# Six kinds of transfer issued from ScalarE's queue instead of the sync queue

### What is the reference?

```python
# x: (16, 112, 256), ctx: (16, 375, 256)
q = split_heads(layernorm(x) @ Wq.T + bq)
k = split_heads(ctx @ Wk.T + bk)
v = split_heads(ctx @ Wv.T + bv)
scores = (einsum('bhqd,bhkd->bhqk', q, k) * tau + delta) / sqrt(16)
x = x + merge_heads(softmax(scores) @ v) @ Wo.T + bo
# then: x = x + switchhead(layernorm(x)), 8 heads, 8 experts of width 128, 2 chosen
```

### What does the change do?

Loads of the context, of `x`, of the residual and of the value weights, the store of `x1`, and the six transfers that stack the queries are now in ScalarE's program, at fixed units of its step. The loads of sequence 0 stay on the sync queue, which keeps the stacking of the keys, the maxima and the store of `x2`. The value loads count on two semaphores in turn, and from the third on wait for an earlier value split.

```diff
@@ block.sync
             def step(b):
-                if has(b + 1):
-                    load_values(b + 1)
-                if has(b + 3):
-                    load_ctx(b + 3)
-                    load_x(b + 3)
                 if has(b):
                     maxima(b, 1)
                 if has(b + 2):
                     stack_k(b + 2, 0)
                 if has(b - 2):
                     store_x2(b - 2)
                 if has(b + 2):
                     stack_k(b + 2, 1)
-                    stack_q(b + 2)
-                if has(b - 1):
-                    store_x1(b - 1)
                 if has(b + 1):
                     maxima(b + 1, 0)
-                if has(b):
-                    load_residual(b)
@@ block.gpsimd
             def v_split(b):
-                pool.wait_ge(s["vst_in"], 16 * b + 16)
+                pool.wait_ge(s[f"vst_in{b % 2}"], 16 * (b // 2) + 16)
@@ block.scalar
+            def load_ctx(b):
+                act.wait_ge(s["c_lo"], b)
+                act.dma_start(cst[:], dr["ctxT"][b]).then_inc(s["ctx_in"], 16)
+            def load_x(b):
+                act.wait_ge(s["xn"], b)
+                act.dma_start(xin[:], dr["x"][b]).then_inc(s["x_in"], 16)
+            def load_residual(b):
+                if b:
+                    act.wait_ge(s["x2"], b)
+                    act.wait_ge(s["x1_out"], 16 * b)
+                act.dma_start(xb[:], dr["x"][b]).then_inc(s["xb_in"], 16)
+            def store_x1(b):
+                act.wait_ge(s["x1"], b + 1)
+                act.dma_start(dr["x1scr"][b], x1[:]).then_inc(s["x1_out"], 16)
+            def load_values(b):
+                if b >= 2:
+                    act.wait_ge(s["v_hi"], b - 1)
+                act.dma_start(t["v_full"][:, :, b * VCH:b * VCH + VCH], dr["vw"][:, :, b * VCH:b * VCH + VCH]).then_inc(s[f"vst_in{b % 2}"], 16)
+            def stack_q(b):
+                act.wait_ge(s["q_hi"], b + 1)
+                act.wait_ge(s["q_lo"], b + 1)
+                slot = qst[b % 3]
+                for half in range(2):
+                    for j, part in enumerate((qh, qh, ql)):
+                        r = 64 * half + DK * j
+                        act.dma_start(slot[r:r + DK, :, S * half:S * half + S].bitcast(F32), part[:, half].bitcast(F32)).then_inc(s["q_in"], 16)
@@ block.scalar, step(b), in unit u
                     if u == 1 and has(b + 2):
                         x_copy(b + 2)
+                    if u == 1 and has(b + 3):
+                        load_ctx(b + 3)
+                        load_x(b + 3)
+                    if u == 2 and has(b - 1):
+                        load_residual(b - 1)
                     if u == 2 and has(b - 1):
                         weighted_copy(b - 1)
+                    if u == 3 and has(b + 1):
+                        load_values(b + 1)
...
+                    if u == 7 and has(b + 2):
+                        stack_q(b + 2)
                     if u == 9 and has(b + 3):
                         c_high(b + 3)
+                    if u == 10 and has(b - 1):
+                        store_x1(b - 1)
```

More of the change, by code:

```diff
@@ L172, in cross_block @@
             "wk_in", "wq_in", "wv_in", "wo_in", "small_in", "w_hi", "w_lo", "d_q", "d_hi", "d_lo", "d_out", "tau", "consts", "keep", "zeros0", "zeros1", "zeros2", "v_ones", "fixed0", "fixed1", "fixed2", "blank",
-            "vst_in", "v_hi", "v_lo",
[1 row of a table added]
             "ctx_in", "x_in", "xb_in", "c_hi", "c_lo", "st", "mv", "ve", "rstd", "xn", "xb", "xT", "xt",
@@ L189, in _ @@
         def _(sp):
[L190 to L204, removed]
             def stack_k(b, half):
@@ L227, in fixed_rows @@
                     sp.dma_start(qst[b][r:r + 2, :, S * half:S * half + S].bitcast(F32), spread(dscr[2:4, 0, 0:S], 1, HALF)).then_inc(s[f"fixed{b}"], 16)
[L229 to L236, removed]
             def maxima(b, n):
@@ L248, in store_x2 @@
                 sp.dma_start(dr["x2scr"][b], x2s[:].bitcast(F32)).then_inc(s["x2_out"], 16)
[L250 to L255, removed]
-            def step(b):
-                if has(b + 1):
-                    load_values(b + 1)
-                if has(b + 3):
-                    load_ctx(b + 3)
-                    load_x(b + 3)
+            def step(b):
                 if has(b):
@@ L270, in step @@
                     stack_k(b + 2, 1)
-                    stack_q(b + 2)
-                if has(b - 1):
-                    store_x1(b - 1)
                 if has(b + 1):
                     maxima(b + 1, 0)
-                if has(b):
-                    load_residual(b)
-            load_ctx(0)
+            sp.dma_start(cst[:], dr["ctxT"][0]).then_inc(s["ctx_in"], 16)
             sp.dma_start(flat(w_full["wk"]), dr["wk"]).then_inc(s["wk_in"], 16)
-            load_x(0)
+            sp.dma_start(xin[:], dr["x"][0]).then_inc(s["x_in"], 16)
             for o, a in ((d_in, dr["delta"]), (bk[:], dr["bk"]), (bq[:], dr["bq"]), (tau4[:], spread(dr["tau"], 0, 128)),
```

### What does the profiler show before the change?

The page is one execution under the profiler, slowest core; times in us unless marked ns, Lnnn a source line. Parts: engine busy times, 40 slices in busy tenths (PEclk is TensorE's granted clock), DMA queues, the critical chain, the costliest instruction groups (busy, mean ns, idle before and its releaser), DMA issues. The chain is left out here.

```text
span 1272.5 us, 21926 instructions
## 1 busy us (share of the span) xinstructions
PE 1121.5 (88%) x7682; PEld 967.3 (76%) x7682; DVE 913.5 (72%) x2016; ACT 458.6 (36%) x1128; POOL 193.8 (15%) x177
## 2 busy tenths in 40 slices
PE   3677878878877699999999999999979999999998
PEld 2566767767765487788888879998967888888887
DVE  4565665666753569978878865656558898898896
ACT  2143444444433232322222223434434344344343
POOL 5032322322321220000000002343302000000000
PEclk9797998998987799999999999989979999999999
DMA  6676677766750701101100014557566656766653
GB/s 125 119 116 130 120 118 138 118 131 121 121 100 23 244 25 34 48 25 47 33 25 34 21 32 137 148 143 211 147 213 209 221 198 217 231 219 208 220 200 107
DMA packets 169911, 161.63 MB, mean 127 GB/s; under 512 B 61132, under 2 KB 162208, under 8 KB 169824
## 3 DMA queue, kind: packets, MB, share of 16 engines
q1 hardware_dynamic: 169824, 160.50, 49.1%
HBM read 113.71 MB, written 22.53 MB: 107 GB/s over the span
## 5 line engine op out<-in xcount | busy, mean ns | idle before, releaser
L1542 PE MATMUL ps<-c_ow,c_wh 128*128 (+1 forms) x896 | 319.4, 401 | 12.6 <-DVE c_wl L1497 12.6
L1543 PE MATMUL ps<-c_ow,c_wl 128*128 (+1 forms) x896 | 252.6, 282 | 0.0
L1154 DVE SCALAR_TENSOR_TENSOR b_acc<-ps,b_gate,b_acc 128x128 f32<-128x128 f32 x672 | 184.6, 343 | 55.1 <-ACT b_acc L1039 54.1
L1542 PEld LDWEIGHTS ps<-c_ow,c_wh 128*128 128x128 f32 x896 | 170.2, 190 | 55.9 <-issue 11.3
L1481 ACT CAST c_wh<-ps 128x512 fp32r<-128x512 f32 x224 | 131.3, 587 | 192.8 <-DVE ps L1503 153.8
L1284 PE MATMUL ps<-v_hi,b_x2r 128*128 128x512 f32 x560 | 183.9, 399 | 3.1 <-DVE b_acc L1154 3.1
L564 DVE TENSOR_REDUCE a_nm<-ps 112x2 f32<-112x750 f32 x128 | 120.0, 937 | 79.3 <-PE ps L699 77.3
L1543 PEld LDWEIGHTS ps<-c_ow,c_wl 128*128 128x128 f32 x896 | 171.0, 191 | 0.0
L1497 DVE TENSOR_TENSOR c_wl<-ps,c_wh 128x512 fp32r<-128x512 f32 x224 | 153.8, 687 | 19.9 <-ACT c_wh L1481 11.2
L1503 DVE TENSOR_TENSOR ps<-c_cx,c_gb 128x512 f32<-128x512 f32 x224 | 154.1, 711 | 19.3 <-DMA c_gb<-gscr 12.5
L1039 ACT ACTIVATE b_acc<-ps,b_gate 128x128 f32<-128x128 f32 x224 | 80.5, 369 | 231.6 <-PE ps L1284 205.8
(11 more groups left out here) (155 smaller groups left out, 1705.1 us busy)
## 6 DMA issues: line engine op xcount, KB each, us to landing
c_gb<-gscr SPq DMA_DIRECT2D x56, 1024.0 KB, 5.0
a_kst<-a_kh SPq DMA_DIRECT2D x64, 188.0 KB
c_ow_full<-in_ow SPq DMA_DIRECT2D x8, 1024.0 KB, 7.9
vscr<-b_acc SPq DMA_DIRECT2D x14, 512.0 KB, 2.6
b_vb<-vscr SPq DMA_DIRECT2D x16, 448.0 KB, 4.4
cscr<-b_cs SPq DMA_DIRECT2D x32, 224.0 KB, 2.4
c_cx<-cscr SPq DMA_DIRECT2D x7, 1024.0 KB, 5.8
a_cst<-in_ctxT SPq DMA_DIRECT2D x16, 376.0 KB, 4.0
```

What stands on the lines that cost most here:

```text
L1154: v.scalar_tensor_tensor(out=acc[i % 2][:, half, h], in0=PS[:, bank(i, n), k * P:(k + 1) * P], scalar=gate[:, H * (i - GROUPS[group(i)][0] ...
L1542: mm(PS[:, 4 + 2 * slot + i], wh[q][:, e, r], ow[:, he], start=(first and e == 0), stop=False, skip_group_check=True)
L1543: m = mm(PS[:, 4 + 2 * slot + i, 0:D], wl[q][:, e, r], ow[:, he, 0], start=False, stop=False, skip_group_check=True)
```

### What were the times without the change?

| what | value |
|---|---|
| time, median of 3 | 1280.45 us (1280.42 to 1280.56) |
| profiled execution, own time | 1274.33 us |
| its span | 1272.5 us |
| PE, DVE, ACT, POOL busy | 88%, 72%, 36%, 15% |
| 200 to 300 us: PE, DVE, ACT, POOL busy | 79.0, 65.2, 41.4, 30.4 us |
| 200 to 300 us: granted TensorE clock, DMA share | 0.91, 0.70 |

### What did the forecast say?

Bound by the chain ending each first-stage block: ScalarE rounds maxima, VectorE takes their rest, sync queue moves them, TensorE starts. 14 x 2.0 = 28 us more, some 3 us sooner start: +25, 1305 us, between 1283 and 1325 eight times in ten.

### Faster or slower?

Change in run time: +1.4%.

| | before | after |
|---|---|---|
| time, median | 1280.43 us (4 runs) | 1297.09 us (4 runs, 1292.62 to 1300.96) |
| ratio | | 1.0136, 95% interval 1.0103 to 1.0169 |
| profiled execution, own time / span | 1274.33 / 1272.5 us | 1292.62 / 1290.8 us |
| first and last transposed score matmul | 54.7, 413.2 us | 54.7, 430.7 us |

The kernel became 16.7 us slower. Of the 18.3 us between the two profiled spans, 17.5 us arise between the first and the last transposed score matmul, that is, inside the steady blocks; the start and the later stages together take 0.8 us more.

What follows compares the result with a forecast made beforehand.

Steps and rivals of the forecast that it cites:

- The rounding starts 1.5 us late in each block.: First stage, each block's end: six query issues hold ScalarE, so rounding of the maxima starts at about 235.3 instead of 233.76.
- The plain transfers add 0.5 us a block.: Earlier in each block: the loads add some 2 us of issue on ScalarE, mostly hidden by banks and idle; 0.5 us charged.
- The sync queue was not late, so relieving it gains little in the steady blocks.: Block's end in the first stage: the sync queue issues the maxima at once, so relieving it gains little; no size given.
- Two queues bring the start forward by 3 us.: Kernel start: first queries, issued from 25.37 us behind the keys on one queue, come some 3 us sooner with two.
- 28 us in fourteen blocks.: First stage: fourteen blocks with both exponentials and query stacking, at 2.0 us each, add 28 us.
- The strongest way to the other side: ScalarE issues cheaply or its idle time fits the delay; only the earlier start remains, about 1277 us; chance of faster 0.17.

### Why was the prediction right, and which of its terms were off?

The prediction was 1305 us, slower by 25; measured were 1297.1 us, slower by 16.7, a ratio of 1.0136 (1.0103 to 1.0169). The main cause is the one forecast: the six issues of the stacked queries occupy ScalarE for 3.8 to 5.2 us a block, ahead of the rounding of the maxima that releases the next block. From ScalarE's attention copy to that rounding a block took 8.11 us instead of 6.25. With the queries alone put back on the sync queue the kernel took 1279.8 us (0.9973, 0.9943 to 1.0003); with the queries alone moved it took 1297.2 us (1.0095, 1.0061 to 1.0129); and the kernel before with no transfer moved and 4.4 us of dead time on ScalarE at that place took 1290.0 us (1.0110, 1.0068 to 1.0151), with 8.02 us from the copy to the rounding. The dead time alone thus delays the rounding as much, and gives a ratio of 1.0110 of the 1.0136, or by the medians 10.6 of the 16.7 us; the two intervals overlap.

Point by point (figures a block are means of 13 blocks of one profiled execution of each kernel, where a tenth or two can differ by chance):

- **"The rounding starts 1.5 us late in each block."** Right in kind, a little small: it was 1.86 us. Two errors nearly cancelled. The issues start while the eighth exponential still runs (in one block at 235.39 us, against its end at 235.87), half a microsecond sooner than was reckoned; but the six take 4.5 us in the mean of 14 blocks, not the 3.7 us that were reckoned from one block of the sync queue, where they take 4.2 us in the mean.
- **"The plain transfers add 0.5 us a block."** Wrong: with them on ScalarE and the queries on the sync queue the block took 22.90 us, against 23.07 before. They are short, 0.3 to 0.6 us each in the mean; that ScalarE waited anyway where they stand is argued. It was luck that this term filled up the one before it: 1.5 + 0.5 = 2.0 us, against a delay of 1.86.
- **"The sync queue was not late, so relieving it gains little in the steady blocks."** The gain was small, as forecast: 22.90 against 23.07 us a block, a time that can't be told from the kernel before. But the reading behind it holds only for some blocks. In six of the thirteen blocks of the kernel before the sync queue was still issuing queries or the store of `x1` when the maxima were ready, and issued them 0.88 to 1.36 us behind the start of the rounding instead of 0.60 to 0.73. Timeline of the kernel before, one such block (the store, the rounding, the maxima):

```profile
163.47 1.38 SPq L252 DMA_DIRECT2D x1scr<-a_xb  x1
...
163.77 0.22 ACT L411 CAST a_mr<-ps 16x112 fp32r<-16x112 f32 x1
...
164.90 1.36 SPq L242 DMA_DIRECT2D a_qst<-a_mx  x2
```

- **"Two queues bring the start forward by 3 us."** Wrong. The first queries were issued from 21.69 us instead of 25.37, but the first scores started at 36.08 instead of 36.15. The DMA share was over 1.0 from 21 to 32 us in both kernels, and the queries took longer to land. That isn't all of it: the share of the kernel after was 0.25 or less from 32 to 35 us, and its last query transfer still landed only at 35.8; why, no run here shows. DMA issues from 20 to 40 us (last column: median us from issue to landing), after and then before:

```profile
a_qst<-a_qh ACTq DMA_DIRECT2D x4, 56.0 KB, 7.6
...
a_qst<-a_ql ACTq DMA_DIRECT2D x2, 56.0 KB, 9.4
```

```profile
a_qst<-a_qh SPq DMA_DIRECT2D x4, 56.0 KB, 5.7
...
a_qst<-a_ql SPq DMA_DIRECT2D x2, 56.0 KB, 6.5
```

  The Trainium skill, "DMA: Bandwidth & Descriptors", section "Issuing engines are not separate DMA queues", states that transfers started by different engines run on the same 16 DMA engines and that only issue time is saved; this trace agrees, 3.7 us sooner issued and 0.07 us sooner used.
- **"28 us in fourteen blocks."** This is the term of the sum that was mis-sized, by what it left out. The late rounding comes to 14 x 1.86 = 26 us, but the rest of the block got 0.65 us shorter, 14 x 0.65 = 9 us given back, which leaves 17. The give-back comes with the delay and not with the transfers: with dead time alone the rest of the block was 0.90 us shorter. The traces show two parts of it. First, behind the delay the sync queue has done its other work: it issued the maxima 0.60 us behind the rounding in every block, not 0.88 in the mean, and the next block's first scores started 3.22 us behind the rounding instead of 3.58. Second, from those scores to the attention copy the block took 12.96 us instead of 13.24, and 3.68 us of that at a granted clock of 0.50 instead of 4.30. Over the blocks of all the kernels a microsecond at the lower clock goes with 0.45 us more, and 0.62 x 0.45 gives the 0.28 us. With dead time alone the parts are 0.39 and 0.51 us, with 3.21 us at the lower clock. The lower clock wasn't shorter in all (5.6 us a block, against 4.7 before); more of it lay ahead of those scores, 1.9 us instead of 0.4. What decides where it lies isn't shown.

The strongest way to the other side, that ScalarE's idle time would swallow the issues, failed because they stand in one lump: ScalarE had gaps of 2.1, 1.5 and 0.8 us there in the block that was read, none of 4.5. With the six issues in three pairs, the rounding was no longer delayed (6.37 and 6.40 us behind the copy). With the last pair behind the rounding the kernel took 1287.4 us (1.0032, 0.9996 to 1.0068), not to be told from the kernel before; with all three ahead of it 1291.0 us (1.0070, 1.0038 to 1.0103), still slower. With the delay gone other costs showed, and they are the two parts of the give-back the other way round. The first scores started 3.78 and 4.10 us behind the rounding instead of 3.58, though the maxima were issued at once (0.66 us); and TensorE spent 5.69 and 4.87 us at the lower clock from there to the attention copy instead of 4.30, which at 0.45 us each is 0.6 and 0.3 us a block. That the maxima landed late because of the traffic of two queues at the same moment is argued, and why more of the lower clock fell there is open; no run here tries either.

### What carries over to other kernels?

Here the issue of a transfer was work of the engine that issues it. Price it by the issue rows of several blocks, in the number of transfers that stand together, and lay it beside the idle gap at that very place: ScalarE, 36% busy, had no gap as long as the lump of six. The label of a wait names what came last among semaphores, and issuing isn't one; when an engine's gap ends with the last row of its own issuing, that row is the cause, whatever the label. And a delay on the releasing chain isn't simply added up over the blocks: here a third of it came back behind it, since the queue at the chain's end was then free and less of TensorE's lower clock fell on the stretch that waits for its work. A reading of one block (the queue isn't late) should be taken from several: it was late in six of thirteen.

### What did the runs show of the hardware that was not expected?

- The same six issues of 56 KB took 3.75 to 5.10 us from first to last on the sync queue (4.2 in the mean of 14 blocks of the kernel before), and 3.8 to 5.2 us, 4.5 in the mean, on ScalarE's queue beside the sync queue's own issuing.
- An issue on ScalarE's queue starts while the instruction ahead of it still runs: the first at 235.39 us, beside an exponential from 235.33 to 235.87, and 0.06 us behind the exponential's start in all fourteen blocks. The next exponential, whose scores had been written from 236.84 us on, waited for the last issue to end and started 0.10 to 0.11 us behind it, again in all fourteen blocks.
- Around the idle stretches at a block's end TensorE's granted clock falls to 0.50, for 3.4 us in some blocks and 6.8 in others of the same kernel (from 196.2 to 199.6 us and from 264.5 to 271.3 in the kernel after). In the kernel before, the stretch from the rounding of the second half's maxima to the next copy of `x`, where this falls, takes 4.2 us in some blocks and 5.7 in others. From a block's first scores to its attention copy, a microsecond at the lower clock went with 0.45 us more, over 91 blocks.
